# Two attention layers on one core: layer 0's scores from one 97-row contraction for two heads

### What does this kernel compute?

```python
# x: (32, 112, 256), ctx: (32, 375, 256); 16 heads in both layers
# layer 0: head dimension 16, weights rounded to -1, 0, 1 times gamma = mean |W|
q = layer_norm(x) @ bit_quant(Wq).T + bq
k = ctx @ bit_quant(Wk).T + bk
v = ctx @ bit_quant(Wv).T + bv
probs = softmax(einsum('bqhd,bkhd->bhqk', q, k) * 16 ** -0.5)
x = x + (einsum('bhqk,bkhd->bqhd', probs, v) @ bit_quant(Wo).T + bo)
# layer 1: head dimension 64
n = x * rsqrt(mean(x ** 2) + eps) * norm_w
q, k, v = n @ wq, ctx @ wk, ctx @ wv
out = x + einsum('bhqk,bkhd->bqhd', softmax(einsum('bqhd,bkhd->bhqk', q, k)), v) @ wo
```

### Which lines change?

Layer 0 gets new operands. K0 has 97 rows for each of eight head pairs: the keys' high half (32 rows), low half, high half again and a row of constants; q0 has the queries' high, high and low half, each head's 16 rows in its own copy and zeros in the other's, and the maximum's row. One matmul of 97 rows gives the scores of a pair, 224 columns wide, so a step of four heads takes two. The halves are made dense on VectorE and GpSimd, and nine DMAs put them in place: three for the keys, six for the queries. The masks are gone, and the query projection writes two tiles rather than four. The columns of the query and key weights are permuted so that the DMAs' order of rows fits. Set-up is fitted to this (biases by number, permuted writes of the weights, fewer fills). The order of turns also changes on all engines: layer 0's keys come ahead of its values, six rather than two of layer 1's row scores are made in the stage before, and V1.0, K1.7 and V1.1 change places around O1. ScalarE, VectorE and SyncE follow TensorE's order in their own lists.

```diff
-LAYER1 = ("V1.2", "V1.3", "mT1", "V1.4", "V1.5", "oT0", "oT1", "O1")
-AHEAD = ("xT0", "q0", "V0.0", "K0.0", "K0.1", "V0.1", "V0.2", "mT0")
+LAYER1 = ("V1.2", "V1.3", "V1.4", "mT1", "V1.5", "oT0", "oT1", "O1")
+AHEAD = ("xT0", "q0", "K0.0", "K0.1", "V0.0", "V0.1", "V0.2", "mT0")
 BODY_TURNS = (
-    ["V1.2", "V1.3", "mT1", "xT0", "V1.4", "V1.5"]
-    + ["q0", "V0.0", "O0", "K0.0", "K0.1", "V0.1", "xT1", "oT0", "V0.2"]
-    + ["q1.0", "oT1", "K1.0", "q1.1"] + [f"K1.{j}" for j in range(1, 8)]
-    + ["mT0", "O1", "V1.0", "V1.1"]
+    ["V1.2", "V1.3", "V1.4", "mT1", "V1.5", "xT0"]
+    + ["q0", "K0.0", "K0.1", "O0", "V0.0", "V0.1", "xT1", "oT0", "V0.2"]
+    + ["K1.0", "q1.0", "oT1", "K1.1", "q1.1", "K1.2", "V1.0", "K1.3", "K1.4", "K1.5", "K1.6", "mT0", "O1", "K1.7", "V1.1"]
 )
...
-        KA = [sb("KA0", [P, 4, S], F16), sb("KA1", [P, H, S], F16)]
-        KB = [sb("KB0", [P, 4, S], F16), sb("KB1", [P, H, S], F16)]
-        qA = [sb("qA0", [P, H, T], F16), sb("qA1", [P, H, T], F16)]
-        qB = [sb("qB0", [P, H, T], F16), sb("qB1", [P, H, T], F16)]
+        K0 = sb("K0", [P, 8, S], F16)
+        q0 = sb("q0", [P, 2, 8, T], F16)
+        kh0 = sb("kh0", [P, KT, S], F16)
+        kl0 = sb("kl0", [P, KT, S], F16)
...
+
+            def gather_keys0(n):
+
+                sp.wait_ge(k_lo[0], n * 2 + 2)
+                for rows, half in ((0, kh0), (32, kl0), (64, kh0)):
+                    sp.dma_start(K0[rows:rows + 32, :, :], half[:]).then_inc(k0_in, 16)
+
+            def gather_queries0(n):
+
+                sp.wait_ge(ql0_ready, n + 1)
+                for rows, half in ((0, qh0), (32, qh0), (64, ql0)):
+                    for head in range(2):
+                        at = rows + 16 * head
+                        sp.dma_start(q0[at:at + 16, head, :, :], half[64 * head:64 * head + 64, :, :]
+                                     ).then_inc(q0_in, 16)
...
-                    sp.dma_start(qB[0][r:r + 1, 8 * odd:8 * odd + 8, :], mT[0][8 * odd:8 * odd + 8, :]
-                                 ).then_inc(mrow_in[0], 16)
+                sp.dma_start(q0[96:97, :, :, :].rearrange("o h u n -> o (h u) n"), mT[0][0:H, :]).then_inc(mrow_in[0], 16)
 
...
                 pe.wait_ge(xTl_ready[0], b + 1)
-                for s in range(4):
+                for t in range(KT):
                     for n, (k, xx) in enumerate((k, xx) for k in range(KT) for xx in (xTh[0], xTl[0])):
-                        mm = pe.matmul(bank[:, T * s:T * s + T], wqd0[:, k, s, :], xx[:, k, :],
+                        mm = pe.matmul(bank[:, T * t:T * t + T], wt0[:, k, P * t:P * t + P], xx[:, k, :],
...
                 if layer == 1:
                     pe.wait_ge(k_lo[1], b * H + h + 1)
-                tile = KA[layer][:, h if layer else h // 4, :]
-                pe.matmul(mps[0:T, h % 2, 0:S], qA[layer][:, h, :], tile, start=True, stop=True
-                          ).then_inc(max_full[layer], 1)
+                    q, k = qA[:, h, :], KA[:, h, :]
+                else:
+                    q, k = q0[0:96, h % 2, h // 2, :], K0[0:96, h // 2, :]
+                pe.matmul(mps[0:T, h % 2, 0:S], q, k, start=True, stop=True).then_inc(max_full[layer], 1)
...
                 if layer == 0:
-                    pe.matmul(sps[0:rows, u % 2, 0:G], KA[0][:, g, at:at + rows],
-                              qA[0][:, 4 * g:4 * g + 4, :], start=True, stop=False)
-                    mm = pe.matmul(sps[0:rows, u % 2, 0:G], KB[0][:, g, at:at + rows],
-                                   qB[0][:, place0(g, 0):place0(g, 3) + 1, :], start=False, stop=True)
+                    for i in range(2):
+                        mm = pe.matmul(sps[0:rows, u % 2, 2 * T * i:2 * T * i + 2 * T], K0[:, 2 * g + i, at:at + rows],
+                                       q0[:, :, 2 * g + i, :], start=True, stop=True)
...
                     if n is not None:
                         weigh(0, u, n)
                         weigh(0, u + 1, n)
-                    if b is not None and u in (0, 4, 8):
-                        value_tile1(2 + u // 4, b, 1 - parity)
-                if b is not None:
-                    value_tile1(5, b, 1 - parity)
+                    if b is not None and u == 6:
+                        transpose_max(1, b)
+                    if b is not None and u < 8:
+                        value_tile1(2 + u // 2, b, 1 - parity)
...
-                    if m is not None and u == 2:
+                    if m is not None and u == 0:
                         pe.wait_ge(ctx_split, m + 1)
-                        value_tile0(0, m, 1 - parity)
+                        key_tile0(0, m, 1 - parity)
                     if n is not None and u == 4:
                         project_out(0, n)
                     if m is not None and u == 6:
-                        key_tile0(1, m, 1 - parity)
+                        value_tile0(0, m, 1 - parity)
...
                     if m is not None:
-                        pe.wait_ge(k_lo[0], m * 4 + 4)
-                        pe.wait_ge(qA0_ready, m + 1)
+                        pe.wait_ge(q0_in, m * 96 + 96)
+                        pe.wait_ge(k0_in, m * 48 + 48)
                     rows0(range(0, 2), m)
+                    key_tile1(0, n, parity)
+                    rows0(range(2, 4), m)
                     queries1(0, n)
                     if b is not None:
                         transpose_out(1, b)
-                    rows0(range(2, 4), m)
-                    key_tile1(0, n, parity)
+                    rows0(range(4, 6), m)
+                    key_tile1(1, n, parity)
+                    rows0(range(6, 8), m)
                     queries1(1, n)
-                    for j in range(1, 8):
-                        key_tile1(j, n, parity)
-                        if j < 7:
-                            rows0(range(2 * j + 2, 2 * j + 4), m)
+                    key_tile1(2, n, parity)
+                    rows0(range(8, 10), m)
+                    if b is None:
+                        pe.wait_ge(w1_lo, 3)
+                    value_tile1(0, n, parity)
+                    key_tile1(3, n, parity)
+                    rows0(range(10, 12), m)
+                    key_tile1(4, n, parity)
+                    rows0(range(12, 14), m)
+                    key_tile1(5, n, parity)
+                    rows0(range(14, H), m)
+                    key_tile1(6, n, parity)
                     if m is not None:
                         transpose_max(0, m)
                     if b is not None:
                         project_out(1, b)
-                    if b is None:
-                        pe.wait_ge(w1_lo, 3)
-                    value_tile1(0, n, parity)
                     pe.wait_ge(qA1_ready, n * 2 + 1)
-                    rows1(range(EARLY), n)
+                    rows1(range(0, 2), n)
+                    key_tile1(7, n, parity)
+                    rows1(range(2, 4), n)
                     value_tile1(1, n, parity)
...
+                    rows1(range(4, EARLY), n)
...
-                nc.vector.tensor_copy(KA[0][0:64, 2 * t, :], k32[0][0:64, t, :])
-                nc.vector.tensor_copy(KA[0][64:P, 2 * t + 1, :], k32[0][64:P, t, :]).then_inc(k0_hi, 1)
+                nc.vector.tensor_copy(kh0[:, t, :], k32[0][:, t, :]).then_inc(k0_hi, 1)
...
-                for s in range(4):
-                    i = nc.vector.tensor_scalar(q32_0[:, s, :], proj[:, bank, T * s:T * s + T], gam[:, 0:1],
-                                                bqd[:, s:s + 1], ALU.mult, ALU.add)
-                i.then_inc(proj_read[bank], 1)
+                nc.vector.scalar_tensor_tensor(out=q32_0[:], in0=proj[:, bank, 0:2 * T].rearrange("p (t n) -> p t n", n=T),
+                                               scalar=gam[:, 0:1],
+                                               in1=bqp[:].unsqueeze(2).to_broadcast([P, KT, T]),
+                                               op0=ALU.mult, op1=ALU.add).then_inc(proj_read[bank], 1)
                 taken(dve, "q0", nb)
                 nc.vector.tensor_copy(qh0[:], q32_0[:]).then_inc(qh0_ready, 1)
-
-            def mask_queries0_hi(nb):
-                dve.wait_ge(qh0_ready, nb + 1)
-                for j in range(4):
-                    i = nc.vector.tensor_scalar(qA[0][:, j:H:4, :], qh0[:], mask[:, j:j + 1], None, ALU.mult)
-                i.then_inc(qA0_ready, 1)
-
-            def mask_queries0_lo(nb):
-                dve.wait_ge(ql0_ready, nb + 1)
-                for j in range(4):
-                    for odd in range(2):
-                        r = slice(64 * odd, 64 * odd + 64)
-                        i = nc.vector.tensor_scalar(qB[0][r, 8 * odd + j:8 * odd + 8:4, :], ql0[r, odd:4:2, :],
-                                                    mask[r, j:j + 1], None, ALU.mult)
-                i.then_inc(q0_ready, 1)
 
             def queries1_hi(half, odds, b):
...
-                if m is not None:
-                    mask_queries0_hi(m)
-                if n is not None:
```

(162 more changed lines are left out.)

92 lines of the change are left out of this document (35 added, 57 removed).

### What does the profiler show before the change?

The page is one execution under the profiler, slowest core; times in us unless marked ns, Lnnn a source line. Parts: engine busy times, 40 slices in busy tenths (PEclk is TensorE's granted clock), DMA queues, the critical chain, the costliest instruction groups (busy, mean ns, idle before and its releaser), DMA issues.

```text
span 1921.8 us, 51824 instructions
## 1 busy us (share of the span) xinstructions
PE 1739.1 (90%) x20930; PEld 1196.0 (62%) x20930; DVE 1429.1 (74%) x3355; ACT 1129.7 (59%) x2501; POOL 994.3 (52%) x1077
## 2 busy tenths in 40 slices
PE   2589999999999999999999999999999999999998
PEld 1356666666666666666666666666666666666665
DVE  7777777777777777777777778777778777777763
ACT  1366666566666566566566566566566566566554
POOL 5245654455554455564455564455564455564444
PEclk8699999999999999999999999999999999999999
DMA  2111110111110111110111110111110111110111
GB/s 83 59 28 34 35 20 20 35 30 35 35 25 16 35 30 35 35 31 10 35 30 35 35 34 6 35 30 34 35 35 6 35 33 32 35 35 6 35 21 22
DMA packets 66173, 59.26 MB, mean 31 GB/s; under 512 B 6689, under 2 KB 65169, under 8 KB 65937
## 3 DMA queue, kind: packets, MB, share of 16 engines
q1 hardware_dynamic: 65936, 55.96, 13.1%
HBM read 21.32 MB, written 3.67 MB: 13 GB/s over the span
## 4 chain that ended last, share of the span: by engine, by line
PE 59%; DVE 18%; ACT 17%; issue 3%; POOL 2%; DMA 1%; SPq 1%; POOLq 0%; DVEq 0%; ACTq 0%
PE proj L428 13%; ACT KA L685 11%; PE ops L495 7%; ACT k L686 6%; PE mps L449 5%; PE proj L522 5%; DVE mx L941 4%; PE proj L417 4%; DVE qA L916 4%; PE ops L488 4%; PE sps L471 3%; PE sps L464 3%; DVE qh L911 3%; PE sps L472 2%; PE sps L466 2%
## 5 line engine op out<-in xcount | busy, mean ns | idle before, releaser
L1153 POOL TENSOR_TENSOR KA<-k,KA 64x375 f16<-64x375 f32 x640 | 582.5, 910 | 271.0 <-DVE KA L860 178.8
L941 DVE TENSOR_REDUCE mx<-mps 112x1 f32<-112x375 f32 x1024 | 525.9, 544 | 212.4 <-PE mps L449 207.0
L738 ACT ACTIVATE prob<-sps 128x448 f32<-128x448 f32 (+1 forms) x768 | 408.1, 542 | 237.6 <-PE sps L472 192.6
L449 PE MATMUL mps<-KA,qA 128*112 128x375 f16 x1024 | 293.4, 332 | 32.8 <-DVE mx L941 23.1
L699 ACT ACTIVATE V<-proj 128x512 f32<-128x512 f32 (+1 forms) x192 | 114.9, 599 | 297.1 <-PE proj L428 297.1
L685 ACT ACTIVATE KA<-proj 64x375 f16<-64x375 f32 x512 | 242.6, 474 | 54.3 <-PE proj L417 51.3
L495 PE MATMUL ops<-V,prob 128*64 128x65 f32 (+3 forms) x6144 | 220.2, 223 | 0.0
L1153 POOL TENSOR_TENSOR xTl<-xT,xTh 128x224 f16<-128x224 f32 x64 | 45.2, 706 | 324.3 <-DVE xTh L901 321.9
L449 PEld LDWEIGHTS mps<-KA,qA 128*112 128x112 f16 x1024 | 129.4, 130 | 133.0 <-DVE mx L941 63.1
L495 PEld LDWEIGHTS ops<-V,prob 128*64 128x64 f32 (+3 forms) x6144 | 193.6, 130 | 27.2 <-issue 14.6
L471 PE MATMUL sps<-qA,KA 128*128 128x112 f16 (+1 forms) x1536 | 196.3, 217 | 12.6 <-ACT prob L738 11.4
(11 more groups left out here) (119 smaller groups left out, 3581.6 us busy)
## 6 DMA issues: line engine op xcount, KB each, us to landing
KB<-KA SPq DMA_DIRECT2D x64, 375.0 KB, 5.7
ctx<-in_ctxT SPq DMA_DIRECT2D x32, 375.0 KB, 3.8
KB<-KA SPq DMA_DIRECT2D x64, 93.8 KB, 2.4
x<-in_x SPq DMA_DIRECT2D x32, 112.0 KB, 3.1
out<-xout SPq DMA_DIRECT2D x32, 112.0 KB, 5.5
qB<-mT SPq DMA_DIRECT2D x128, 1.8 KB
wraw<-in_wk SPq DMA_DIRECT2D x1, 1024.0 KB, 6.5
wraw<-in_wq SPq DMA_DIRECT2D x1, 1024.0 KB, 8.6
```

The source lines that it names most:

```text
L449: pe.matmul(mps[0:T, h % 2, 0:S], qA[layer][:, h, :], tile, start=True, stop=True).then_inc(max_full[layer], 1)
L738: nc.scalar.activation(prob[0:rows, u % 4, :], sps[0:rows, u % 2, 0:G], ACT.Exp, scale=SCALE1 if layer else SCALE0).then_inc(exp_done[laye ...
L941: nc.vector.tensor_reduce(mx[layer][0:T, at:at + 1], mps[0:T, h % 2, 0:S], AX.X, ALU.max).then_inc(max_done[layer], 1)
L1153: nc.gpsimd.tensor_tensor(out, a, hi, ALU.subtract).then_inc(done, 1)
```

### How fast was the old version?

| | before |
|---|---|
| time, median of 3 (range) | 1923.44 us (1922.5 to 1924.72) |
| profiled execution: time, span | 1924.9 us, 1921.8 us |
| busy PE / PE weight load / DVE / ACT / POOL | 1739.1 / 1196.0 / 1429.1 / 1129.7 / 994.3 us |
| share of the span, PE / DVE / ACT / POOL | 90 / 74 / 59 / 52 % |
| window 890 to 1006 us: PE busy, granted clock | 108.61 of 116 us, 1.00 |
| of one pass, layer 0's stage (974.64 to 994.41 us): PE, DVE, ACT, POOL busy | 18.95, 13.96, 10.88, 6.53 us |
| layer 1's stage (994.41 to 1012.17 us) | 16.58, 14.71, 11.77, 8.64 us |
| projections and layer 0's row scores (1012.17 to 1032.50 us) | 18.66, 15.22, 12.80, 15.59 us |
| DVE masks: qB L924, qA L916; cast qh L911; q L907 | 92.9, 72.8; 49.3; 41.6 us |
| DVE casts of layer 0's keys, L859 and L860 | 22.2, 23.3 us |
| PE idle before layer 0's output projection, L515 | 31.3 us, ended by POOL ol |
| DMA KB<-KA, issue to landing: 93.8 KB (layer 0), 375.0 KB (layer 1) | 2.4, 5.7 us |

### What was predicted before the run?

The prediction took TensorE to bound the kernel nearly everywhere (busy 1739.1 of 1921.8 us): 1923 - 137 (scores) - 13 (query projection) - 40 (waits) = 1733 us, with a little for new waits 1737 us, range 1695 to 1790.

### Did it help?

Slower: a run takes 5.8% more time than it did.

The kernel after took 2034.9 us (median of 4, 2032.73 to 2037.04), against 1922.97 us for the kernel before on the same chip: a ratio of 1.058 (95% interval 1.056 to 1.060), 112 us more. The forecast was 1737 us, on the other side and far outside its range. One execution further down, of the kernel with x early and no key gathers, ran at a granted clock of 0.56 (2728.92 us) and is left out of that kernel's median.

A forecast was written before the change was run, and what follows sets the result against it.

The forecast's parts named there:

- What leaves TensorE leaves the time, as long as the others keep up.: Layer 0's scores stage: TensorE full (18.95 of 19.77 us), VectorE, ScalarE, GpSimd 13.96 us or less; removed TensorE work shortens the time.
- reading of the steady state: Whole kernel: TensorE busy 108.61 of 116 us in what the prediction called a steady pass.
- half of 275 us, 137 us: Layer 0's scores: a step streams 448 columns instead of 896, so half of the four forms' 275.0 us goes.
- the 13 us of the query projection: Query projection: 8 matmuls instead of 16 save 0.4 of 0.80 us in each of 32 batches.
- 40 us back from the waits before the two output projections.: TensorE's idle before layer 0's (31.3 us) and layer 1's (33.6 us) output projections: 40 us returned together.
- new waits: Projections' stage: some saving returns as waits for VectorE and ScalarE; a little added, from 1733 to 1737 us.
- The gathers stay nearly hidden.: Nine added DMAs a batch, landing in an estimated 5 to 7 us, nearly hidden before layer 1's row scores.
- the 15 us of lead: Head of layer 1's stage: keys are projected over 15 us before the row scores want them.
- strongest way to the other side: Gathers land late, TensorE stands over 6 us before layer 0's row scores in 32 passes, about 1950 us; slower overall 0.03.
- the 150 us of TensorE's work: TensorE work removed: 137 us from layer 0's scores and 13 us from the query projection, together 150 us.

### Why the forecast of a gain was wrong

The main cause of the 112 us loss is the load of the next batch's x, which the new order makes late. It costs 175 us: with x loaded ahead of the copy of the keys and the store, and the sum on GpSimd that frees its tile made earlier, the kernel took 1859.85 us instead of 2034.9. The new order in the kernel before, with the old operands, made that one slower by 177 us (2101.82 against 1924.43 us), and the early x took 156 of them back (1945.55 us). The new operands are a gain: 67 us in the new order as it is, 86 us with x early. The forecast was too low without the late x too: 1859.85 us is 70 us above the end of its range, for the reasons in the points on the scores, the 40 us and the gathers.

- **"What leaves TensorE leaves the time, as long as the others keep up."** This failed. The forecast compared the busy times of the engines (13.96 us or less in a stage of 19.77 us) and never asked when x arrives. VectorE had the time and stood some 4.9 us a pass for a 112 KB load (150.9 us in 31 passes; 1.9 us in all before), and TensorE's waits for VectorE's row maxima rose from 23.1 to 130.9 us. The load stood on SyncE, which issues the DMAs, behind a copy that waits for layer 1's last key tile. The new order put that tile behind layer 1's output projection, so x was issued 6.4 us after the projection's end (before 3.3). It also took two value tiles out of the way of the row scores that TensorE makes for VectorE there, so VectorE came to x sooner, 5.9 us after the projection's end (before 8.0). These two are read from the trace of one pass; no run took them apart. The forecast's reading of the steady state was loose as well: the 116 us in which TensorE was busy 108.61 are two passes of 57.38 us, not one.

- **What the stall costs beyond its length.** In the pass shown, TensorE stood 3.53 us and then had a granted clock of 0.50, 1.2 GHz, for a value tile of 2.67 us that otherwise takes 1.44 us. When x was loaded early and the time fell by 175 us, TensorE's waits for row maxima fell by 121 and its busy time by 58 (1726.1 to 1667.9 us) for the same instructions, slower work counted as work; 37 us of it were in the value tiles of 128 rows (328.7 to 291.7 us). The Trainium skill, page "TensorE: Matmul & The Clock Gate", section "What's actually happening", describes a gate with these two levels, set by how busy the engine has been; this case's trace agrees, at 0.50 behind the stall and 1.00 before it and later.

- **The scores: "half of 275 us, 137 us".** The mechanism was right, the size wrong, by 64 us: 275 us was the sum of four groups' busy times, and matmuls overlap, so the two of a step were both counted for their whole length (mean 358 and 356 ns). In the chain of waits each of the two advanced it by 0.19 us, and the two new ones together by 0.19 us:

```profile
976.41 0.19 PE sps L464
976.60 0.19 PE sps L466
```

```profile
974.15 0.19 PE sps L476 x2
```

  The first is the kernel before, the second the one after. A step saves 0.19 us, and 12 steps in 32 batches 73 us. With the 13 us of the query projection (0.4 of 0.80 us a batch), which no run measured alone, that is an estimate of 86 us. Measured with x out of the way in both: 1945.55 less 1859.85, also 86 us, but that agreement is in part luck. TensorE's busy time fell by 77 us (1744.9 to 1667.9), not 86, and waits both came and went: 38.1 us for the key gathers and 8 us more for the context's low half came, while 37 us for layer 1's normalised x, ahead of which VectorE had made the masks, and 11 us for row maxima went. The Trainium skill, page "Perfetto Trace Analysis", section "Identifying the Most-Contended Engine", warns that matmul busy share measures poorly how close TensorE is to its limit, because matmuls are pipelined. This trace agrees that it misleads, but not in the direction: the page has such instructions look smaller, and here the four groups' busy time was the larger, 275 us for work that advanced the chain by 384 x 0.38 = 146 us.

- **"40 us back from the waits before the two output projections."** Half right. The one before layer 0's fell from 31.3 to 1.8 us. The one before layer 1's stayed at 32.8 us: it is still set by ScalarE reading a key tile, only the last but one, and the value tile that now lies among the key tiles lies four of them earlier. The new order brought waits of its own: 19.7 us for the context's low half, since layer 0's keys now come first in the stage and the split stands at the end of the stage before, and 17.0 us for the low half of x ahead of the query projection (before, 0.7 and 0.3 us). For new waits the forecast had added 4 us. With the old operands and x early the new order is a net loss of 22 us (1945.55 against 1923.21), not a gain.

- **"The gathers stay nearly hidden."** Too low, and put at next to nothing in the sum: without the three key gathers the kernel took 22 us less, and 30 us less with x early. A gather landed 4.6 us after its issue (median), sooner than the 5 to 7 us of the forecast, but the 15 us of lead were mostly used up before it: in the pass read, the keys' projection began 16 us ahead of the row scores, and the first gather was issued only 6.6 us ahead, when VectorE's and GpSimd's halves of the second key tile were ready. The chain of waits of that pass:

```profile
984.09 0.81 PE proj L387 x4
...
992.46 0.91 POOL kl L1142
...
993.39 0.58 SPq L301
...
994.65 5.21 DMA K<-kh
...
1000.00 0.50 PE mps L461 x2
```

  The forecast's strongest way to the other side blamed these DMAs, with over 6 us a pass. They cost about 1 us a pass; the way it really went was not in the forecast at all.

Put in a row: 1923 + 22 for the order + 175 for the late x - 86 for the operands (gathers in it) = 2034 us. The terms are differences between the runs, so the sum closes by its making and proves nothing more; with the old operands the late x costs 156 us, not 175. What the six query gathers alone cost, and the new operands in the old order, wasn't measured.

### What carries over to other kernels?

Before reordering a pipeline, list for each load what stands ahead of it on its queue and what it waits for, and compare its landing with the new moment of its use; here a 112 KB load that had hardly been waited for (1.9 us in all) cost 175 us, more than the 150 us of TensorE's work that the change was thought to remove. A queue that carries copies, a store and a prefetch should issue the prefetch as soon as its tile is free. Price matmuls by how far each advances the chain, not by busy time or mean length, and look at the granted clock behind a stall such as the one of 3.53 us here.

### What did the runs show of the hardware?

- A TensorE stall of 3.53 us was followed by a granted clock of 0.50, and a stretch of 2.68 us at it; the busy time in the profile's page doesn't show this.
- SyncE needed longer to issue the same load of x when it came close behind the copy and the store: 0.84 us (median) and 3.1 us to landing before, 1.84 us and 4.6 us after. Loaded ahead of them it took 0.58 us and 2.2 us, and the 375 KB load of the context, which then came close behind the store in its place, rose from 0.46 us and 3.9 us to 1.86 us and 5.5 us.
- A matmul of 97 rows and 224 columns advances the chain by half of what 128 rows and 448 columns do (0.19 us for two, against 0.19 us for one): here the columns set the price.
- Three gathers of 187.5 KB each landed 4.5 to 4.6 us after issue (median), and the six of 28 KB after 1.9 us; all nine issued took SyncE 5.6 us in a pass (2.56 for four of the queries', 1.23 for two, 3 x 0.6 for the keys').
